# Two maxima jobs in every even step of a cross attention, none in an odd one

## The diff under test

TensorE's program issues jobs k and k+1 in even step k (job 10 alone in step 10), and no job in odd steps. The order of the jobs, their banks and the waits of the other engines stay. In the last window, which has no next sequence, only step 4 still has its transposes.

```diff
                     for k in range(NCH):
                         scores(w, i, u, h, k)
-                        n = 2 * NJ * (w + 1) + (h if last else NJ * h + k)
-                        bank = (h if last else NJ * h + k) % MR
-                        special = k == JS
-                        if (special if last else k < NJ):
+
+                        for j in ((JS,) if k == JS else ()) if last else range(k, min(k + 2, NJ)) if k % 2 == 0 else ():
+                            n = 2 * NJ * (w + 1) + (h if last else NJ * h + j)
+                            bank = (h if last else NJ * h + j) % MR
                             pe.wait_ge(m_red, n - MR + 1)
-                            mm = None if last else maximum_job(k, bank, it, ut, h, 2 * w + 2 + h)
-                            if special:
+                            mm = None if last else maximum_job(j, bank, it, ut, h, 2 * w + 2 + h)
+                            if j == JS:
                                 other = transposes(bank, 1 - h, None if last and h == 1 else o + 1,
                                                    1 - h, None if first and h == 0 else o - 1)
                                 mm = mm if other is None else other
```

## What the kernel has to compute

```python
scores = einsum('bhqd,bhkd->bhqk', q, k) / sqrt(hd)   # 32 heads of 16, 8 key/value heads
scores = where(mask, scores, min)                     # layer 1 alone
probs = softmax(scores, axis=-1)                      # over 1500 keys
out = einsum('bhqk,bhkd->bhqd', probs, v)
```

## Where the time went without the edit

| what | value |
|---|---|
| time, median of 3 runs | 2578.84 us (2576.21 to 2583.64) |
| profiled execution: its own time | 2575.98 us |
| profiled execution: its span | 2574.2 us |
| TensorE matmul busy over the span | 2176.0 us (85%) |
| VectorE busy | 1459.3 us (57%) |
| ScalarE busy | 1176.8 us (46%) |
| maxima reductions L1567, both layers | 785.8 us busy, x704 |
| exponentials L1526, both layers | 751.1 us busy, x1536 |
| output copies L1517 (one a half) from 880 to 1300 us, in layer 0 | x29 |

### Profiler output for the unedited kernel

The page is one execution under the profiler, slowest core; times in us unless marked ns, Lnnn a source line. Parts: engine busy times, 40 slices in busy tenths (PEclk is TensorE's granted clock), DMA queues, the critical chain, the costliest instruction groups (busy, mean ns, idle before and its releaser), DMA issues. The chain is left out here.

```text
span 2574.2 us, 53837 instructions
## 1 busy us (share of the span) xinstructions
PE 2176.0 (85%) x22810; PEld 1309.8 (51%) x22810; DVE 1459.3 (57%) x2220; ACT 1176.8 (46%) x2332; POOL 141.0 (5%) x174
## 2 busy tenths in 40 slices
PE   6999999998992888888867888888539999999966
PEld 4666666666660333333335666666404555555433
DVE  4344254344343888888714444444347777777636
ACT  3343343343330788888831222222107777777721
POOL 1011011011000000000000000000000000000000
PEclk9999999999995999999988999998759999999986
DMA  7545445455425233333260000000162333333120
GB/s 271 180 140 180 159 162 176 140 176 177 125 103 112 56 89 74 84 74 84 52 212 9 18 19 18 18 18 10 24 115 49 73 72 73 73 71 66 38 85 29
DMA packets 149736, 238.29 MB, mean 93 GB/s; under 512 B 77480, under 2 KB 91544, under 8 KB 149496
## 3 DMA queue, kind: packets, MB, share of 16 engines
q1 hardware_dynamic: 149496, 234.86, 33.6%
HBM read 151.56 MB, written 79.07 MB: 90 GB/s over the span
## 5 line engine op out<-in xcount | busy, mean ns | idle before, releaser
L1567 DVE TENSOR_REDUCE xa_mxp<-xa_mps 128x2 f32<-128x1000 f32 (+1 forms) x704 | 785.8, 1147 | 223.7 <-PE xa_mps L1409 174.5
L1526 ACT ACTIVATE xa_p<-xa_sps 128x448 f32<-128x448 f32 (+1 forms) x1536 | 751.1, 541 | 323.5 <-PE xa_sps L1462 311.1
L1462 PE MATMUL xa_sps<-xa_qst,xa_kst 50*128 50x224 f16 (+2 forms) x3072 | 358.6, 264 | 68.3 <-ACT xa_p L1526 66.2
L1409 PE MATMUL xa_mps<-xa_kst,xa_qst 48*128 48x500 f16 (+3 forms) x1536 | 296.5, 399 | 99.0 <-DMA xa_kst<-xa_const 88.6
L1448 PE MATMUL xa_ops<-xa_p,xa_v 128*32 128x224 f32 x6144 | 369.7, 359 | 0.0
L1462 PEld LDWEIGHTS xa_sps<-xa_qst,xa_kst 50*128 50x128 f16 (+2 forms) x3072 | 167.6, 98 | 338.2 <-ACT xa_p L1526 301.4
L1448 PEld LDWEIGHTS xa_ops<-xa_p,xa_v 128*32 128x32 f32 x6144 | 164.4, 109 | 156.8 <-issue 54.4
L285 DVE SCALAR_TENSOR_TENSOR kv_klo<-kv_kps,kv_khi 128x500 f16<-128x500 f32 x96 | 65.2, 679 | 297.1 <-ACT kv_khi L240 297.1
L213 PE MATMUL kv_vps<-kv_whi,kv_clo 128*128 128x256 f16 (+1 forms) x768 | 217.5, 283 | 2.1 <-issue 2.1
L213 PE MATMUL kv_vps<-kv_whi,kv_chi 128*128 128x256 f16 (+1 forms) x768 | 218.0, 284 | 1.2
L213 PE MATMUL kv_vps<-kv_wlo,kv_chi 128*128 128x256 f16 (+1 forms) x768 | 217.9, 284 | 0.0
(11 more groups left out here) (170 smaller groups left out, 2453.0 us busy)
## 6 DMA issues: line engine op xcount, KB each, us to landing
kv_ctx<-in_ctxT SPq DMA_DIRECT2D x64, 750.0 KB, 9.4
scr_v<-kv_vout SPq DMA_DIRECT2D x32, 824.0 KB
xa_v<-scr_v SPq DMA_DIRECT2D x32, 824.0 KB
scr_k<-kv_khi SPq DMA_DIRECT2D x64, 375.0 KB
xa_kst<-scr_k SPq DMA_DIRECT2D x64, 281.2 KB, 4.0
xa_kst<-scr_k SPq DMA_DIRECT2D x32, 562.5 KB
scr_k<-kv_klo SPq DMA_DIRECT2D x32, 375.0 KB
scr_x<-sa_x SPq DMA_DIRECT2D x16, 256.0 KB
```

The lines of the kernel that those rows point to most:

```text
L1409: mm = pe.matmul(mps[bank][row:row + n, 512 * r:512 * r + NP], qst[ut][b:b + CR, a0, cols], kst[ut][b:b + CR, a0, keys(part)], start=True, ...
L1462: mm = pe.matmul(sps[(n + r) % SR][0:rows_of(k), s * QG:(s + 1) * QG], kst[u][b:b + KR, a0, ch], qst[u][b:b + KR, a0, :], start=True, stop ...
L1526: nc.scalar.activation(p[0:rows, n % PR, :], sps[n % SR][0:rows, 0:QP], ACT.Exp).then_inc(p_sb, 1)
L1567: return nc.vector.tensor_reduce(dst, src, AX.X, ALU.max)
```

## Timing with the edit

The kernel now needs 0.94% less time.

| | before | after |
|---|---|---|
| time, median of 4 runs | 2577.56 us (2576.21 to 2583.64) | 2556.38 us (2552.02 to 2560.03) |
| ratio after/before, 95% interval | | 0.9906 (0.989 to 0.9923) |
| profiled execution: its own time, its span | 2575.98, 2574.2 us | 2552.02, 2550.2 us |
| half window in the steady part of layer 0 | 14.58 us | 14.12 us |
| half window in the steady part of layer 1 | 16.75 us | 16.32 us |

The kernel became faster by 21 us. (The two medians alone give a ratio of 0.9918, inside the interval.) The last four rows are distances of starts of the output copy L1517, which runs once a half. Both layers gave: 14.6 us in layer 0 and 12.1 us in layer 1. What lies outside these two stretches was 2.7 us longer in this execution, so that the span fell by 24.0 us. The halves repeat to 0.01 us nearly everywhere, so a hundredth of a microsecond in a half can be read.

The account below looks back on a forecast made before the run. The prediction took a TensorE-ScalarE loop, limited by VectorE's reductions and two banks, to pace layer 0, and TensorE to be 99.6% busy in layer 1. About 5 us plus 3 us off 2579 gave 2571 us, range 2552 to 2592.

Parts of the forecast that it names:

- the loop takes 2.53 us a pair of steps: Layer 0, TensorE and ScalarE: 1.0 us to the odd scores plus 1.53 us after; moving a 0.3 us job gives some 2.2.
- The forecast's half of 14.75 us before the change: Layer 0: following one half's steps with the read durations gave 14.75 us before and 14.6 after, 0.15 us less.
- the second job of a pair waits for the reduction of the second job before it: Two maxima banks: TensorE waits before the odd scores, so a pair can't beat two VectorE reductions, 2.26 us.
- VectorE needs about 13.1 us of a half of layer 0: Layer 0: reductions every 1.13 us, the short job, negated maxima and the transposes' followers need about 13.1 us a half.
- in layer 1, with TensorE busy 99.6%, only 0.1 us a half could go: Layer 1: TensorE's work stays the same; only brief waits for ScalarE at the odd scores go, 3 us in all.
- the length of a half before is 14.48 us: Layer 0 before the change: a half window takes 14.48 us, from 420 us by 29 output copies.
- loads and the maxima's way back keep their steps: Loads and the maxima's way back through memory were taken to keep their steps.
- The strongest way to the slower side: Second job's bank freed later: TensorE stands 0.4 us more a half, ScalarE starves, 64 halves cost 25 us: 2604 us.

## Review

### Why the prediction named the right cause and too small a size

The forecast was 2571 us, 8 us faster, within a range of 2552 to 2592 us, with 45 in 100 for faster by over 0.3%. The kernel took 2556.38 us, 21 us less. The direction and the mechanism held; the sum was too small by more than half, and that the time lies in the range is owed to the range's width and not to the sum.

The main cause of the gain: an even step's scores, their exponential on ScalarE and the odd step's scores form a loop of 1.0 us, and the maxima job that stood behind the odd scores came on top of it, while TensorE waited for ScalarE behind the even scores. The change put that job into the waiting time. With the exponential cut from 541 to 354 ns, the kernel without the change took 2533.87 us and the one with it 2541.81; a half of layer 0 was 0.23 us longer with the change and one of layer 1 0.13 us, where with the whole exponential they were 0.46 and 0.43 us shorter. So without that wait for ScalarE there is nothing to gain. With both jobs in the odd step instead of the even one the kernel took 2726.99 us, 146 more than before.

- That the loop takes 2.53 us a pair of steps before and would fall to some 2.2. Right in kind. But 2.53 was read from one pair, steps 8 and 9, and three of the six pairs of a half took 2.40; where nothing else held TensorE, in steps 0 and 1, the pair went from 2.40 to 2.19 us, a fall of 0.21 and not of 0.3. The forecast's half of 14.75 us before the change was already above the 14.58 measured.
- That the second job of a pair waits for the reduction of the second job before it. Right as a mechanism: in layer 0 a wait of the maxima jobs for VectorE, 17.1 us between 880 and 1300 us, is new, while the scores' wait for ScalarE fell from 56.0 to 20.8 us.
- That VectorE needs about 13.1 us of a half of layer 0. This is the first mis-sized term. It needs 12.5: ten reductions 1.11 us apart, 1.31 for the short one with all that follows it on VectorE, and 0.08 for the negated maxima. The forecast had 1.13 us for each of the ten, from five in 5.65 us, a stretch that holds the whole duration of the last one; that leaves 1.8 us of the 13.1 for the rest, where 1.39 is measured. Its half after the change was 14.6 us, 1.5 more than the 13.1; measured are 14.12, 1.6 more than the 12.5. So VectorE's work put too high by 0.6 us is about what the forecast's half was too long by, 0.48. That is an estimate: no run changed VectorE's work, and the forecast's way through the steps isn't given. The difference was forecast as 0.15 us a half and measured as 0.46, 32 times.
- That in layer 1, with TensorE busy 99.6%, only 0.1 us a half could go. This is the second mis-sized term: 0.43 us went. Three pairs had a wait of up to 0.18 us for ScalarE inside what the profile counts as busy (a job held TensorE for 0.60 us alone and 0.42 in company), and gained 0.15 to 0.20 each. Steps 8 and 9 gained 0.13, and not from ScalarE, as they did so with the halved exponential too; together 0.67, less 0.25 in the pair with the transposes. With halved exponentials the kernel before fell from 16.75 to 16.19 us a half and the changed one stayed at 16.32, which shows that ScalarE was in the most of it. The forecast also took TensorE's work to be the same, and had no term for these two pairs.
- That the length of a half before is 14.48 us, from 29 copies in 420 us. The starts of two copies give 14.58; a count in a fixed stretch is off by up to one copy.
- That loads and the maxima's way back keep their steps, right as far as the traces show: no wait for them appears among the largest on TensorE in the steady halves.
- The strongest way to the slower side, a bank that comes free later than counted, at 0.4 us more a half, didn't come as a loss. TensorE's new wait for VectorE in layer 0 is even 0.6 us a half (17.1 us over some 30 halves), but the wait for ScalarE that went is 1.2.

### What to carry to other kernels

Find the loop through the engines first, and then ask of each piece of work whether it stands in the loop or in a shadow of it: the same job cost its full 0.2 to 0.4 us behind the odd scores. Behind the even ones it cost nothing in layer 0 as long as its bank was free (two jobs stood in the 1.0 us between the scores of steps 0 and 1); in layer 1, where TensorE waited only 0.18 us, only 0.18 us of its 0.42 were free. When one engine's loop is shortened, the next engine's work can limit the gain, as VectorE's reductions did in layer 0, so that term has to be measured from start to start in the timeline, and not summed from durations that overlap. A matmul engine that is shown 99.6% busy can still hold waits: compare the spacing of the same job alone and in company.

### What the runs showed of the hardware that wasn't expected

Where TensorE goes over to a group of matmuls with another number of weight columns (the second figure in 104*32), it takes about 0.1 us more. In layer 1, from the scores (128 columns) to the next group takes 0.40 us if that is a job of 128 columns, and 0.48 or 0.49 if it is a job of 64 or of 32 columns or the weighted sums (32 columns). In layer 0 these are 0.21 (1014.98 to 1015.19 us before the change) and 0.29 or 0.30 us. After a job of 128 columns the weighted sums begin after 0.51 us and another such job after 0.42. After the job of 32 columns the weighted sums, also 32 wide, begin after 0.43 us (2153.19 to 2153.62 us before the change), but the scores only after 0.54 (2152.62 to 2153.16 us after it). The rows of the kernel after:

```profile
2152.62 0.61 PE L1417 MATMUL xa_mps<-xa_kst,xa_qst 104*32 104x500 f16 x8
2153.16 0.56 PE L1462 MATMUL xa_sps<-xa_qst,xa_kst 106*128 106x224 f16 x4
2153.64 0.96 PE L1448 MATMUL xa_ops<-xa_p,xa_v 128*32 128x224 f32 x16
```

This would explain most of the 0.25 us that the pair of steps 4 and 5 lost in layer 1: job 5 had stood between the scores and the weighted sums and shared the shape of the latter; beside the transposes it adds two such changes, some 0.2 us. It would explain the 0.13 us that steps 8 and 9 gained as well: with their two jobs of 64 columns side by side there is one such change less. That it is the shape and not the number format or another property of these groups was not tested by a run of its own. The Trainium skill states in TensorEngine Tiling (Array Packing), Tiling Modes, that changing the tiling mode drains TensorE; it gives no time for it, and these traces agree as far as each such change cost 0.08 to 0.11 us; the draining itself isn't seen in them.
